# Graph network layer on one core: the transposed one-hots are built by VectorE from slot numbers read back through DRAM, not turned by TensorE

## The chip, the cores and the metric

One core of one Trainium2 chip runs the whole program. The metric is the device time of one execution in microseconds (us). TensorE is PE, VectorE DVE, ScalarE ACT, GpSimd POOL, and SyncE SP; a weight load of TensorE is PEld.

## The reference, cut to what matters

```python
# x (3125, 64); src, dst (53125,), sorted by dst; edge_weight (53125, 1)
edge_in = concatenate([h[row], h[col], dist], axis=1)     # row = src, col = dst
e = silu(edge_in @ eW1 + eb1)
e = silu(e @ eW2 + eb2)                                   # (53125, 128)
agg = segment_sum(e, row, num_segments=3125)
out = silu(concatenate([h, agg], axis=1) @ nW1 + nb1) @ nW2 + nb2
result = layernorm(x + out)
```

## The kernel before, in words

**Two sides of an edge.** The nodes are split into 25 windows (node mod 25) of 125 nodes. For `row` the product `h @ eW1[0:64]` is held in SBUF as `p_table`, three bf16 parts for each window; rows 125 to 127 of it hold the weight row of `dist`. For `col` the product is a table in DRAM, `q_table`, of which POOL gathers rows.

**Sort.** The edges are sorted on the chip by window into tiles of 128 slots, 440 tiles in all. This is done in nine chunks (`LOAD`, L33): DVE counts (MATCH, SCAN, TOTAL, OFFSET, SUM, SLOTS), builds one-hots (`sort`, L1104) and PE adds them up in `sort_ps`. `read_sorted(k)` (READ) takes from PSUM the gather index `q_index` (L1145), the slot's node within its window `lo` (kept as `lo2`, L1160) and the edge weight in three bf16 parts.

**Groups.** Four tiles make a group; there are 110, one per step m of the main loops. For a group POOL issues four indirect DMAs (`q_rows`, L661), 128 rows of 512 bytes each, at most RING = 6 groups ahead of PE (`first_done(g - RING)`), and waits at a chunk's first group (0, 6, 13, 23, 34, 47, 59, 72, 85) for that chunk's `index_ready`. DVE builds the one-hot `hot` [slot, node in window] (`one_hots`, L1172), ACT puts the weight parts in its last three columns (`place_weights`, L525), PE turns it with four transposes (`turn`, L774) into `turn_ps`, and ACT copies it to `hotT` (`turned`, L538). `first_layer` transposes the gathered rows into `pre_ps` and adds `p_table[window] x hotT` (16 matmuls); ACT applies silu (L544); `second_layer` (9 matmuls, L669 like all of `mm`) and silu (L550) follow. `segment` multiplies by an f32 copy of `hot` (`convert`, L530) into the one bank `seg_ps`, and DVE adds the four results to `agg` at the window's place (`add_segments`, L1187).

**Order of the work.** It is written by hand: `plan()` fills VECTOR and TENSOR, tables of sort parts by step m. PE does in step m `first_layer(m)`, `second_layer(m - 2)`, `turn(m + 2)`, `segment(m - 4)`, then the TENSOR parts. DVE does `one_hots(m + 3)`, `add_segments(m - 5)`, then the VECTOR parts; READ of chunks 1, 2, 3 stands at steps 2, 9 and 19. From step 99 (`TIGHT`) on the layers of one group follow each other more closely, and the node stage and the layer norm are woven in behind them. Each engine runs its list in order.

The two lists, as the code has them:

```python
for m in range(GROUPS):                 # VectorE
    if m + 3 < GROUPS:
        one_hots(m + 3)
    if 5 <= m <= TIGHT:
        add_segments(m - 5)
...
if g == 0 or chunk_of(g) != chunk_of(g - 1):      # GpSimd
    pool.wait_ge(index_ready, chunk_of(g) + 1)
if g >= RING:
    pool.wait_ge(*first_done(g - RING))
```

Of the kernel before, what the change touches and what calls it, by code (L numbers as in the profile page):

```python
# [6 lines left out]
BF16 = mybir.dt.bfloat16  # L7
# [8 lines left out]
LO = 125  # L16
# [38 lines left out]
HOT_RING = 5  # L55

SORTS = 3
TURNED = 3
# [12 lines left out]

def batches(k):
    return [(a, min(BATCH, LOAD[k] - a)) for a in range(0, LOAD[k], BATCH)]


MATCH, SCAN, TOTAL, OFFSET, SUM, SLOTS, DEST, WINDOW, SORT, READ, CARRY, CLOSE, ENCODE, NODES_OF, NODE_X, RESIDUAL = (
    "match", "scan", "total", "offset", "sum", "slots", "dest", "window", "sort", "read", "carry", "close", "encode",
    "nodes_of", "node_x", "residual")
# [9 lines left out]
def sorts(k, hots, steps):  # L88

    for i, (v, t) in enumerate(zip(hots, steps)):  # L90
        at(VECTOR, v, (SORT, k, i))
        at(TENSOR, t, (SORT, k, i))
        HOT_STEP.append(v)
    assert len(hots) == len(steps) == len(batches(k))


HOT_STEP = [-1] * len(batches(0))


def plan():  # L100
# [50 lines left out]
    for i in range(4):  # L151
        at(VECTOR, 85 + 2 * i, (RESIDUAL, 0, i))

# [6 lines left out]
CARRY_AT = {s + 1: k for s, parts in TENSOR.items() for name, k, i in parts if name == CARRY}  # L160

SORT_STEP = [-1] * len(batches(0)) + [s for s in sorted(TENSOR) for name, k, i in TENSOR[s] if name == SORT]

SIGNALLED = [n for n, s in enumerate(SORT_STEP) if s < 0 or n + SORTS < len(HOT_STEP) and HOT_STEP[n + SORTS] < s + 2]
# [36 lines left out]
def build(nc, x, src, dst, edge_weight, eW1, eb1, eW2, eb2, nW1, nb1, nW2, nb2, out):  # L201
    with ExitStack() as ctx:
# [6 lines left out]
        def sem(name):  # L209
# [3 lines left out]

        iota_i = sb("iota_i", [128, 512], I32)
# [8 lines left out]
        four_p = sb("four_p", [128, 1])  # L223
        ident_f = sb("ident_f", [128, 128])
# [72 lines left out]
        w_parts = sb("w_parts", [128, TABLE, SPLITS], BF16)  # L297
# [5 lines left out]
        hot = sb("hot", [128, HOT_RING, GT, 128], BF16)  # L303
        hot32 = sb("hot32", [128, 4, GT, LO])
        hotT = sb("hotT", [128, TURNED, GT * 128], BF16)
# [12 lines left out]
        turn_ps = ps("turn_ps", [128, 512])  # L318
        hotT_ps = turn_ps[:, 0:256].bitcast(BF16)
        restT_ps = turn_ps[0:V * WIN, 256:320].bitcast(BF16)  # L320
        flat_ps = [t[:].rearrange("p v c -> p (v c)") for t in sort_ps]
        earlier_ps = [t[0:EP, 0:WIN] for t in flat_ps]
# [6 lines left out]
        seg_ps = ps("seg_ps", [128, 512])  # L329
        y_banks = [e_ps[1], turn_ps, pre_ps[0], e_ps[0], turn_ps, pre_ps[0]]  # L330
# [6 lines left out]
                 "totals_ready offsets_ready dest_ready dests_ready upto_ready window_ready window_read rest_ready restT_ready "  # L337
                 "to_ready hots_ready sort_mm sorted_ready index_ready sort_read w_split w_full w_parted "
                 "hot_ready w_placed hotT_ps_ready hotT_ready hot32_ready step_ready pre_ready h1_ready e_ready e2_ready seg_ready "
# [4 lines left out]
         totals_ready, offsets_ready, dest_ready, dests_ready, upto_ready, window_ready, window_read, rest_ready, restT_ready,  # L344
         to_ready, hots_ready, sort_mm, sorted_ready, index_ready, sort_read, w_split, w_full, w_parted,
         hot_ready, w_placed, hotT_ps_ready, hotT_ready, hot32_ready, step_ready, pre_ready, h1_ready, e_ready, e2_ready, seg_ready,
         agg_added, agg_whole, hx_ps_ready, hx_ready, x_centred, hid_ps_ready, hid_summed, hid_ready, y_ready, y_read, ln_var, ln_squares, ln_sd, ln_done, out_stored) = (
            sem(n) for n in names)
        rows_in = [sem(f"rows_in{i}") for i in range(RING)]

# [13 lines left out]
        def turn_done(g):  # L364
            return (hotT_ps_ready, g + 1) if g < 2 else (step_ready, g - 1) if g - 2 <= TIGHT else (hotT_ps_ready, g - TIGHT)
# [14 lines left out]
        def _(sp):  # L380
# [32 lines left out]

            for i, (b0, b1) in enumerate(LAST_SPLIT):
# [7 lines left out]
        def _(act):  # L422
# [28 lines left out]
            def split_weights(k):  # L451

                n, c = FULL[k], COLS[k]
                bank = sort_ps[k % 2]
                act.wait_ge(sort_read, k + 1)
                where = [(starts(k) if k else 0, n, slice(0, n))]
                if k == CHUNKS - 1:
                    where.append((FLUSH, WIN, slice(n, c)))
                parts = [bank[:, 0, :], w_rest[:, 1, :], w_rest[:, 2, :]]
                for s in range(SPLITS):  # L460
                    if s == 1:
                        act.wait_ge(w_split, k + 1)
                    for t0, size, cols in where:
                        if cols.start:

                            last.then_inc(w_full, 1)
                            act.wait_ge(w_full, s + 1)
                        last = A.activation(table(w_parts, t0, size, SPLITS)[:, :, s], parts[s][:, cols], ACT.Copy)
                    if s == 0 and k < CHUNKS - 1:
                        A.activation(rest[:], bank[:, :, n:n + WIN], ACT.Copy).then_inc(rest_ready, 1)  # L470
                last.then_inc(w_parted, 1)

            def starts(k):
                return nc.values_load_multi_w_load_instructions(
                    queue_i[0:1, k:k + 1], engines=(ENG.Activation,), min_val=0, max_val=EP * COL0[k] // SLOT,
                    skip_runtime_bounds_check_because="no more full tiles than edges / 128")[1][0]
# [36 lines left out]
            for i in range(2, len(PARTS)):  # L513
                copy_part(i)
                if i == 7:
                    split_weights(0)
# [796 lines left out]
```

## Time and profile before

| | |
|---|---|
| median of 3 runs | 663.32 us (661.84 to 664.51) |
| the profiled execution, own time | 666.91 us |
| its span | 665.1 us |
| mean granted TensorE clock | 0.958 of full |
| busy | PE 594.8, PEld 473.7, DVE 480.7, ACT 307.3, POOL 460.2 us |

The rows that follow are from that one execution, with times from the start of its span. Busy time of POOL is the time in which it writes the descriptors of a gather, not the time in which the data moves. The engines overlap, so their sums say nothing by themselves; what matters is which engine others wait for.

### The profile page before, as it was taken

How to read it: one execution, taken by the hardware profiler on the slowest of the kernel's cores; microseconds unless marked ns; L12 is line 12 of the kernel's file. 1: busy time of each engine (PE TensorE's matmuls, PEld its weight loads, DVE VectorE, ACT ScalarE, POOL GpSimd, SP SyncE). 2: the span in 40 equal slices, each digit the busy share in tenths (PEclk: the TensorE clock that was granted, in tenths of full speed). 3: DMA queues.
4: the chain of work that ended last, by engine and by line, in shares of the span. 5: the costliest groups of instructions: out<-in, count | busy, mean ns of one | idle time of the engine just before them, and what ended most of it. 6: DMA issues, size and time to landing. Idle time of an engine off the chain costs nothing.

```text
span 665.1 us, 15562 instructions
## 1 busy us (share of the span) xinstructions
PE 594.8 (89%) x4815; PEld 473.7 (71%) x4815; DVE 480.7 (72%) x1582; ACT 307.3 (46%) x707; POOL 460.2 (69%) x459
## 2 busy tenths in 40 slices
PE   5887889978989999898999899989999999879995
PEld 3455677856778878676777787768878777768774
DVE  5988999999998898969786887697744433224355
ACT  6533533533545464444444354444446444544555
POOL 2027777777577777877777777777777777777730
PEclk9898989979999999999999899998989899989998
DMA  4301111111121111111112111111111121128621
GB/s 110 102 11 48 50 49 51 51 49 41 36 53 49 49 53 49 46 53 48 51 46 54 48 49 48 49 50 53 48 53 53 48 57 49 54 54 47 60 34 50
DMA packets 17077, 34.15 MB, mean 51 GB/s; under 512 B 8118, under 2 KB 9335, under 8 KB 17000
## 3 DMA queue, kind: packets, MB, share of 16 engines
q0 software_dynamic: 14080, 28.86, 19.0%
q1 hardware_dynamic: 2478, 3.36, 1.8%
q10 hardware_dynamic: 442, 0.93, 0.5%
q8 instruction: 45, 0.74, 0.5%
q14 instruction: 32, 0.26, 0.1%
HBM read 30.67 MB, written 2.40 MB: 50 GB/s over the span
## 4 chain that ended last, share of the span: by engine, by line
POOL 48%; DVE 20%; issue 17%; PE 10%; DMA 4%; DVEq 1%; ACTq 0%; POOLq 0%
POOL q_rows L661 48%; DVE load_hot L1126 5%; DMA q_rows<-q_table,q_index 3%; PE pre_ps L669 3%; PE e_ps L669 3%; PE sort_ps L669 2%; DVE agg L1187 1%; DVE row_hot L1122 1%; PE seg_ps L669 1%; DVE col_hot L1121 1%; DVE count L987 1%; DVE place L1022 1%; DVE slot L1027 1%; DVE hot L1172 1%; DVE place L1026 1%
## 5 line engine op out<-in xcount | busy, mean ns | idle before, releaser
L661 POOL DMA_INDIRECT q_rows<-q_table,q_index x440 | 456.6, 1038 | 179.0 <-issue 131.4
L1187 DVE TENSOR_TENSOR agg<-agg,seg_ps 128x125 f32 x416 | 93.7, 281 | 121.9 <-PE seg_ps L669 119.3
L538 ACT ACTIVATE hotT<-turn_ps 128x512 bf16<-128x512 bf16 x110 | 65.5, 596 | 250.5 <-PE seg_ps L669 244.1
L669 PE MATMUL pre_ps<-hotT,p_table 128*128 128x128 bf16 x1320 | 154.2, 223 | 0.2
L669 PE MATMUL pre_ps<-ident_f,q_rows 128*128 128x128 f32 x440 | 126.4, 287 | 27.0 <-DMA q_rows<-q_table,q_index 25.8
L669 PE MATMUL seg_ps<-hot,e 128*128 128x125 f32 x880 | 127.7, 290 | 15.3 <-DVE agg L1187 15.3
L669 PEld LDWEIGHTS pre_ps<-hotT,p_table 128*128 x1320 | 121.7, 99 | 21.0 <-issue 2.2
L669 PE MATMUL e_ps<-w_sb,h 128*128 128x128 f32 x880 | 132.2, 295 | 0.0
L669 PEld LDWEIGHTS e_ps<-w_sb,h 128*128 128x128 f32 x880 | 110.7, 197 | 25.7 <-issue 25.7
L669 PEld LDWEIGHTS seg_ps<-hot,e 128*128 128x128 f32 x880 | 112.2, 200 | 17.9 <-issue 17.3
L1126 DVE TENSOR_TENSOR load_hot<-col_hot,load 125x600 bf16<-125x600 bf16 (+9 forms) x296 | 109.8, 432 | 0.0
L669 PEld LDWEIGHTS pre_ps<-ident_f,q_rows 128*128 128x128 f32 x440 | 63.2, 144 | 42.8 <-DMA q_rows<-q_table,q_index 38.5
L669 PE MATMUL sort_ps<-load_hot,row_hot 125*128 125x400 bf16 (+4 forms) x425 | 83.3, 336 | 5.3 <-DVE load_hot L1126 3.6
L544 ACT ACTIVATE h<-pre_ps,eb_sb 128x512 f32<-128x512 f32 x110 | 75.2, 684 | 13.6 <-PE pre_ps L669 13.6
L550 ACT ACTIVATE e<-e_ps 128x512 f32<-128x512 f32 x110 | 66.0, 600 | 10.5 <-PE e_ps L669 10.5
L530 ACT ACTIVATE hot<-hot 128x500 f32<-128x500 bf16 x110 | 69.2, 629 | 0.0
L669 PEld LDWEIGHTS sort_ps<-load_hot,row_hot 125*128 125x128 bf16 x425 | 42.6, 102 | 30.0 <-DVE load_hot L1126 6.1
L1172 DVE TENSOR_TENSOR hot<-iota_b,lo 128x512 bf16<-128x512 bf16 x110 | 45.8, 418 | 21.7 <-ACT hot L530 21.1
L774 PE MATMUL turn_ps<-ident_b,hot 128*128 128x128 bf16 x440 | 43.7, 223 | 1.4 <-ACT hot L525 1.4
L669 PE MATMUL e_ps<-b_rows,ones 3*128 3x512 bf16 x110 | 43.0, 391 | 0.0
L1122 DVE TENSOR_TENSOR row_hot<-iota_b,row 125x768 bf16<-125x768 bf16 (+2 forms) x74 | 39.6, 535 | 0.0
L774 PEld LDWEIGHTS turn_ps<-ident_b,hot 128*128 128x128 bf16 x440 | 34.3, 101 | 3.2 <-ACT hot L525 1.0
(184 smaller groups left out, 467.1 us busy)
## 6 DMA issues: line engine op xcount, KB each, us to landing
q_rows<-q_table,q_index POOLq DMA_INDIRECT x440, 2.6
q_table<-q_in_sb SPq DMA_DIRECT2D x1, 784.0 KB
x_sb<-in_x_dram ACTq DMA_DIRECT2D x1, 700.0 KB
q_table<-q_in_sb SPq DMA_DIRECT2D x1, 616.0 KB
out_dram<-x_sb SPq DMA_DIRECT2D x1, 364.0 KB
out_dram<-x_sb SPq DMA_DIRECT2D x1, 224.0 KB
w_in<-in_edge_weight_dram SPq DMA_DIRECT2D x1, 185.9 KB
dst_i<-in_dst_dram SPq DMA_DIRECT2D x1, 185.9 KB
```

The lines of the kernel that those rows point to most:

```text
L530: A.activation(hot32[:, g % 4], hot[:, g % HOT_RING, :, 0:LO], ACT.Copy).then_inc(hot32_ready, 1)
L538: A.activation(hotT[:, g % TURNED, :], hotT_ps, ACT.Copy).then_inc(hotT_ready, 1)
L544: A.activation(h1[:, m % 2, :], pre_ps[m % 2][:], ACT.Silu, bias=eb1_sb[:, 0:1]).then_inc(h1_ready, 1)
L550: A.activation(e2[:, m % 2, :], e_ps[m % 2][:], ACT.Silu).then_inc(e2_ready, 1)
L661: P.indirect_dma_start(q_rows[:, g % RING, j, :], None, q_table, bass.IndirectOffsetOnAxis(ap=q_index[:, GT * g + j:GT * g + j + 1], axis= ...
L669: return nc.tensor.matmul(o, lhsT, rhs, start=start, stop=stop, **kw)
L774: last = nc.tensor.transpose(hotT_ps[:, j * 128:(j + 1) * 128], hot[:, g % HOT_RING, j, :], ident_b[:])
L987: scanned[k, i + 1] = mark(D.tensor_tensor_scan(count[:, a:b], ones[0:EP, 0:1].to_broadcast([EP, b - a]), in_win[:, a:b], 0.0, ALU.mult, A ...
L1122: D.tensor_tensor(pairs(row_hot[:, q, 0:m, :]), iota(SLOT), each(row2[:, a:a + m, :], SLOT), ALU.is_equal).then_inc(hots_ready, 1)
L1126: D.tensor_tensor(pairs(load_hot[:, q, 0:m, v, 0:c]), pairs(col_hot[:, q, 0:m, 0:c]), each(load[:, c0:c0 + m, v, :], c), ALU.mult).then_in ...
L1172: D.tensor_tensor(pairs(hot[:, g % HOT_RING]), iota1_b[:].rearrange("p (a b) -> p a b", b=2).unsqueeze(1).to_broadcast([128, GT, 64, 2]), ...
L1187: D.tensor_tensor(o, o, seg_ps[:, j * LO:(j + 1) * LO], ALU.add).then_inc(agg_added, 1)
```

## The change

`turn`, `turned`, `place_weights` and the bank `turn_ps` go. After READ(k) ACT packs `lo` and the three weight parts of the chunk's tiles into `lay`; a new part LAY, one step after READ, has PE transpose the four planes into the chunk's sort bank and ACT copy them to `layT` [tile, plane, slot]. SP stores `layT` to a table in DRAM (`slot_table`) and, for each group, reads back the `lo` row to all 128 partitions (`lo_wide`) and the weight rows to partitions 125 to 127 of `hotT`, up to AHEAD = 6 groups ahead. DVE makes `hotT[0:125]` with one `tensor_scalar` per group (`one_hots_turned`). `hot` is 126 columns wide, a ring of 3, and is built in its own step. The freed bank is a second `seg_ps` up to step 99, and the add goes from step m + 5 to m + 6. Carried edges (CARRY) are turned in their own step.

```diff
+AHEAD = 6
+HOTS32 = 5
-HOT_RING = 5
-TURNED = 3
+    for s in list(VECTOR):
+        for name, k, i in VECTOR[s]:
+            if name == READ:
+                at(TENSOR, s + 1, (LAY, k, 0))
...
# SyncE
+            def store_slots(k):
+                n = FULL[k]
+                sp.wait_ge(layT_ready, k + 1)
...
+                sp.dma_start(by_tile[where], layT[0:n]).then_inc(lay_stored[k % 2], 16)
+                sp.wait_ge(lay_stored[k % 2], 16 * (k // 2 + 1))
...
+            for g in range(GROUPS):
+                if g == 0 or chunk_of(g) != chunk_of(g - 1):
+                    store_slots(chunk_of(g))
+                if g >= AHEAD:
+                    sp.wait_ge(*first_done(g - AHEAD))
+                    sp.wait_ge(hotT_ready, g - AHEAD + 1)
+                slots = slot_table[:, GT * g:GT * g + GT, :].rearrange("v t s -> v (t s)")
+                sp.dma_start(lo_wide[:, g % AHEAD, :], slots[0:1].to_broadcast([128, GT * SLOT])).then_inc(slots_in[g % AHEAD], 16)
+                sp.dma_start(hotT[LO:128, g % AHEAD, :], slots[1:1 + SPLITS]).then_inc(slots_in[g % AHEAD], 16)
# ScalarE
+                A.activation(lay[:, 1, 0:c], bank[:, 0, 0:c], ACT.Copy)
...
+                A.activation(lay[:, 0, 0:c], lo_i[:, 0:c], ACT.Copy)
+                A.activation(lay[:, 2:4, 0:c], w_rest[:, 1:3, 0:c], ACT.Copy).then_inc(w_parted, 1)
+            def turn_lay(k):
+                act.wait_ge(layT_ps_ready, k + 1)
...
+                A.activation(layT[0:laid(k)], layT_ps[k % 2][0:laid(k)], ACT.Copy).then_inc(layT_ready, 1)
-            def place_weights(g):
-            def turned(g):
...
-                if m <= TIGHT:
-                    place_weights(m + 3)
-                    turned(m + 2)
+                if m >= 1:
+                    convert(m - 1)
# TensorE
+                elif name == LAY:
+                    pe.wait_ge(w_parted, k + 1)
+                    if k:
+                        pe.wait_ge(restT_ready, k)
+                    for v in range(1 + SPLITS):
+                        last = nc.tensor.transpose(layT_ps[k % 2][0:laid(k), v, :], lay[:, v, 0:laid(k)], ident_b[:])
+                    last.then_inc(layT_ps_ready, 1)
-            def turn(g):
...
+                pe.wait_ge(slots_in[m % AHEAD], 32 * (m // AHEAD + 1))
...
-                if m >= 1:
+                if m >= TIGHT:
                     pe.wait_ge(agg_added, m * GT)
+                elif m >= 2:
+                    pe.wait_ge(agg_added, (m - 1) * GT)
-            p_parts(3)
+            p_parts(2)
+            part(LAY, 0, 0)
+            p_parts(1)
...
-                if m + 2 < GROUPS:
-                    last = turn(m + 2)
# VectorE
+            def one_hots_turned(g):
+                dve.wait_ge(slots_in[g % AHEAD], 32 * (g // AHEAD + 1))
+                D.tensor_scalar(hotT[0:LO, g % AHEAD, :], lo_wide[0:LO, g % AHEAD, :], next_p[0:LO, 0:1], None,
+                                ALU.is_equal).then_inc(hotT_ready, 1)
...
-            one_hots(0)
-            one_hots(1)
-            one_hots(2)
...
+                if name == OFFSET:
+                    one_hots_turned(0)
...
             for m in range(GROUPS):
-                if m + 3 < GROUPS:
-                    one_hots(m + 3)
-                if 5 <= m <= TIGHT:
+                if 6 <= m <= TIGHT:
+                    add_segments(m - 6)
+                if m + 1 < GROUPS:
+                    one_hots_turned(m + 1)
+                one_hots(m)
+                if m == TIGHT:
                     add_segments(m - 5)
```

## Rows read from the trace of the kernel before

**Rows 1.** Groups by form: busy us, mean ns, idle before and what ended it.

```profile
L661 POOL DMA_INDIRECT q_rows<-q_table,q_index x440 | 456.6, 1038 | 179.0 <-issue 131.4 <-DVE q_index L1145 45.4 <-PE seg_ps L669 1.5
```

**Rows 2.** Timeline of POOL: start, length, and the idle time before it.

```profile
45.37 1.11 POOL L661 DMA_INDIRECT q_rows<-q_table,q_index  x1 [40.51 <-DVE q_index L1145]
...
177.22 0.95 POOL L661 DMA_INDIRECT q_rows<-q_table,q_index  x1 [4.93 <-DVE q_index L1145]
...
639.49 0.95 POOL L661 DMA_INDIRECT q_rows<-q_table,q_index  x1 [0.31 <-issue]
```

**Rows 3.** Stretches: busy us (count) of PE, PEld, DVE, ACT, POOL; clock; DMA share.

```profile
45.00:177.00 132.00, 111.72 (x881) 87.11 (x880) 125.66 (x429) 56.28 (x135) 99.18 (x92) 0.92 0.17 47
177.00:640.00 463.00, 430.44 (x3667) 351.85 (x3666) 305.98 (x996) 214.58 (x484) 356.98 (x348) 0.97 0.23 51
62.00:177.00 115.00, 100.02 (x831) 79.36 (x832) 111.12 (x368) 51.15 (x119) 86.12 (x80) 0.93 0.17 48
593.00:640.00 47.00, 44.31 (x394) 37.05 (x394) 18.40 (x67) 25.48 (x52) 35.72 (x38) 1.00 0.61 54
```

**Rows 4.** Timeline of DVE and POOL around READ of chunks 0, 3 and 4.

```profile
46.10 1.15 DVE L1172 TENSOR_TENSOR hot<-iota_b,lo 128x512 bf16<-128x512 bf16 x3
...
87.53 0.42 DVE L1172 TENSOR_TENSOR hot<-iota_b,lo 128x512 bf16<-128x512 bf16 x1
...
175.93 0.88 DVE L1187 TENSOR_TENSOR agg<-agg,seg_ps 128x125 f32 x4
176.73 0.22 DVE L1145 TENSOR_SCALAR q_index<-sort_ps 128x69 int32 x1
...
228.75 0.23 DVE L1145 TENSOR_SCALAR q_index<-sort_ps 128x75 int32 x1
...
236.82 1.19 POOL L661 DMA_INDIRECT q_rows<-q_table,q_index  x1 [0.30 <-issue]
```

**Rows 5.** Groups by form; the third is a line's own view (min/median/max ns).

```profile
L1172 DVE TENSOR_TENSOR hot<-iota_b,lo 128x512 bf16<-128x512 bf16 x110 | 45.8, 418 | 21.7 <-ACT hot L530 21.1
L774 PE MATMUL turn_ps<-ident_b,hot 128*128 128x128 bf16 x440 | 43.7, 223 | 1.4 <-ACT hot L525 1.4
L1051 DVE TENSOR_SCALAR dest_hot<-iota_f,dest_col x8: 368/408/409, 57.6 to 441.7; 100x400 bf16<-100x400 f32 x5, 100x320 bf16<-100x320 f32 x1, 100x352 bf16<-100x352 f32 x1, 100x376 bf16<-100x376 f32 x1
L1187 DVE TENSOR_TENSOR agg<-agg,seg_ps 128x125 f32 x416 | 93.7, 281 | 121.9 <-PE seg_ps L669 119.3 <-DVE agg L1187 1.6
L1201 DVE TENSOR_TENSOR agg<-agg 128x500 f32<-128x500 f32 x6 | 4.0, 674 | 0.0
```

**Rows 6.** Chain that ended last, 634 to 640 us: start, length, what.

```profile
634.47 4.33 DMA q_rows<-q_table,q_index
...
638.85 1.18 PE pre_ps L669 x10
```

**Rows 7.** Timeline, DVE beside POOL, at 273 and at 374 us.

```profile
273.01 1.56 DVE L987 TENSOR_TENSOR_SCAN count<-ones,in_win 125x676 bf16<-125x676 f32 x1
...
273.07 2.25 POOL L661 DMA_INDIRECT q_rows<-q_table,q_index  x1 [0.31 <-issue]
...
373.85 0.95 POOL L661 DMA_INDIRECT q_rows<-q_table,q_index  x1 [0.30 <-issue]
...
374.42 0.40 DVE L1032 TENSOR_SCALAR tile<-slot 125x52 f32<-125x52 f32 x1
```

**Rows 8.** Landing times of two transfers, then timeline of ACT, DVE and PE.

```profile
q_rows<-q_table,q_index POOLq DMA_INDIRECT x440, 2.6
...
eb_sb<-in_L_gnn_eb_dram SPq DMA_DIRECT2D x1, 0.5 KB, 5.0
...
46.97 0.43 ACT L468 ACTIVATE w_parts<-w_rest 128x49 bf16<-128x49 f32 x2
...
54.86 0.13 DVE L1016 CAST queue_i<-queue_f 1x1 int32<-1x1 f32 x1
...
81.00 0.38 PE L669 MATMUL sort_ps<-total,ones 125*125 125x25 f32 x2
```

More of the change, by code:

```diff
@@ L69, in chunk_of, with laid @@
     return CHUNKS - 1
+def laid(k):
+    return COLS[k] if k == CHUNKS - 1 else FULL[k]
 def batches(k):
     return [(a, min(BATCH, LOAD[k] - a)) for a in range(0, LOAD[k], BATCH)]
-MATCH, SCAN, TOTAL, OFFSET, SUM, SLOTS, DEST, WINDOW, SORT, READ, CARRY, CLOSE, ENCODE, NODES_OF, NODE_X, RESIDUAL = (
+MATCH, SCAN, TOTAL, OFFSET, SUM, SLOTS, DEST, WINDOW, SORT, READ, CARRY, CLOSE, ENCODE, NODES_OF, NODE_X, RESIDUAL, LAY = (
     "match", "scan", "total", "offset", "sum", "slots", "dest", "window", "sort", "read", "carry", "close", "encode",
-    "nodes_of", "node_x", "residual")
+    "nodes_of", "node_x", "residual", "lay")
 VECTOR, TENSOR = {}, {}
@@ L349, in build @@
         rows_in = [sem(f"rows_in{i}") for i in range(RING)]
+        lay_stored = [sem(f"lay_stored{i}") for i in range(2)]
+        slots_in = [sem(f"slots_in{i}") for i in range(AHEAD)]
         HOTS = 1 + V
@@ L451, in split_weights @@
             def split_weights(k):
-                n, c = FULL[k], COLS[k]
+                n, c = FULL[k], laid(k)
                 bank = sort_ps[k % 2]
                 act.wait_ge(sort_read, k + 1)
[L456 to L476, printed above, removed]
+                if k:
+                    act.wait_ge(layT_ps_ready, k)
+                A.activation(lay[:, 1, 0:c], bank[:, 0, 0:c], ACT.Copy)
+                if k < CHUNKS - 1:
+                    A.activation(rest[:], bank[:, :, n:n + WIN], ACT.Copy).then_inc(rest_ready, 1)
@@ L605, in _ @@
                     silu2(m - 1)
-                if TIGHT < m < GROUPS - 2:
-                    turned(m + 2)
-                if TIGHT < m < GROUPS - 3:
-                    place_weights(m + 3)
-                convert(m)
+                for name, k, i in TENSOR.get(m, ()):
+                    if name == CARRY:
+                        turn_rest(k)
+                    elif name == LAY:
+                        turn_lay(k)
                 if m in CODED_STEP:
@@ L620, in _ @@
                     hidden(n)
+            convert(GROUPS - 1)
             silu2(GROUPS - 1)
@@ L767, in _ @@
                     p_parts(1)
-            def turn(g):
-                pe.wait_ge(w_placed, g + 1)
-                if g >= 1:
-                    pe.wait_ge(hotT_ready, g)
-                for j in range(GT):
-                    last = nc.tensor.transpose(hotT_ps[:, j * 128:(j + 1) * 128], hot[:, g % HOT_RING, j, :], ident_b[:])
-                if g in CARRY_AT:
-                    pe.wait_ge(rest_ready, CARRY_AT[g])
-                    last = nc.tensor.transpose(restT_ps, rest[:].rearrange("p v b -> p (v b)"), ident_b[:])
-                return last
             p_flat = p_table[:].rearrange("p b s f -> p (b s f)")
@@ L945, in _ @@
             mark(D.tensor_scalar(four_p[:], part_f[:], 4.0, None, ALU.mult))
+            mark(D.tensor_scalar(next_p[:], part_f[:], 1.0, None, ALU.add))
             dve.wait_ge(ident_ready, 1)
@@ L1106, in sort @@
                 if n >= SORTS:
[L1107 to L1110 removed]
+                    dve.wait_ge(sort_mm, n - SORTS + 1)
                 if i == 0:
```

141 lines of the change are left out of this document (68 added, 73 removed).

## The prediction, made before the change was run

> **What bounds the kernel now.** I read the group table first. POOL's gathers come 440 times at a mean of 1038 ns, and nearly all of POOL's other idle time is "issue", 0.3 us before each one; it waited for DVE's `q_index` 45.4 us and for PE 1.5 us in all [rows 1]. The timeline of POOL shows the consequence: an undisturbed gather takes 0.95 us plus 0.30 us of issue, so one starts every 1.25 us, back to back, from 45.37 us to the last at 639.49 us [rows 2]. 440 x 1.25 = 550 us of the 595 us between them is this floor. The table of stretches splits the rest: from 45 to 177 us 92 gathers, from 177 to 640 us 348 in 463 us, where 348 x 1.25 = 435 [rows 3]. So POOL's chain has four parts: a start at 45.4 us, the floor, one hole of 4.93 us before group 23 that ends with DVE's `q_index` of chunk 3 [rows 2], and gathers made longer, some 28 us of them behind 177 us. After the last gather 24.7 us are left. PE is busy 430 of 463 us in the long stretch [rows 3], yet POOL hardly ever waits for it. That makes PE, which the change relieves, the wrong engine for a gain.
>
> Before 177 us the bound is DVE. It is busy 125.66 of 132 us there [rows 3], and the hole shows that its READ(3) is what POOL gets last. Everything that DVE does ahead of READ(3) moves POOL's remaining 348 gathers one for one. Behind it there is room: the index of chunk 4 was written at 228.75 us and first used at 236.82, 8 us later [rows 4].
>
> **The sum, part by part.** It is made against the profiled execution (own time 666.91 us, span 665.1); that lies 3.6 us above the median, so I add the same difference to 663.32.
>
> *Turns leave PE and ACT.* 440 transposes go [rows 5], and with them ACT's copies. None is on POOL's chain: 0 us. The cover is POOL; without it PE's turns would be worth up to 43.7 us, their busy time. PE does run nearly without idle time at the end, 44.3 of 47 us from step 99 on [rows 3], so nine turns of 0.4 us might be cashed there. But group 108 started when its rows landed, 4.33 us after their issue at 634.47 [rows 6], so in that execution the turns give nothing. With the median landing of 2.6 us [rows 8] the rows were in at 637.1 and the gain is capped at 1.8 us. `convert(m - 1)`, 0.63 us, now stands ahead of `silu1(m)` on ACT and can cost a few tenths in those steps. I take -1.0 (-1.8 to +1.0).
>
> *DVE ahead of READ(3).* Out go three early one-hots (1.15 us in all at 46.10, less the 0.08 by which such instructions overlap: 1.07 [rows 4]) and one group of adds, since the add moves a step back (0.80 us from 175.93 to 176.73, and some 0.2 of address loads, so 1.0 [rows 4]); the narrower `hot` saves 21 x 0.005 = 0.1. In come 21 turned compares, groups 0 to 20. No row shows a bf16 `tensor_scalar` of this width. The f32 one costs 0.368 us for 320 elements and 0.408 for 400, 0.5 ns an element; an f32 `tensor_tensor` costs 0.281 for 125 and 0.674 for 500, 1.05 ns, and a bf16 one 0.418 for 512 [rows 5], so bf16 halves it there. If it halves the 0.5 too, the compare lasts about 0.15 + 512 x 0.26 ns = 0.28 us, with a pitch of 0.22, as these instructions overlap. If it does not, the pitch is 0.36, that of the one-hot; at the f32 pair's rate it is 0.62. The lower end is 0.10, the pitch of the smallest ones. There is a surcharge: a small `tensor_scalar` that starts in the second half of a gather is held until the gather ends (0.40 us at 374.42 instead of 0.18, ending with the gather at 374.80 [rows 7]). For a third of the starts by some 0.2 us that is +0.07. So 21 x 0.29 = 6.1 us. Together 6.1 - 1.07 - 1.0 - 0.1 = +3.9 us (0 to +11). From 62 to 177 us DVE is busy 111.1 of 115 us [rows 3], the rest being short gaps between its dependent instructions; it cannot absorb it.
>
> *The round trip through DRAM.* It is three links: LAY on PE and ACT (some 1 us), the store, the load. A gather lands after 2.6 us, a small load of SP after 5.0 [rows 8]; I take 2.5, since the queue is empty here. For group 0: parts ready on ACT at 47.4, turned by 48.6, store in by 51.1, load by 53.9 with its issue. DVE comes to `one_hots_turned(0)`, behind OFFSET(1), at 55.0 - 1.07 = 53.9 us [rows 8]. For group 6: LAY(1) waits in PE's step 3 behind OFFSET(2), which ended at 81.4 [rows 8], so with ACT's copy it is done at 82.4, stored by 85, loaded by 87.8; DVE arrives at step 5 at about 87.9 (87.53 before [rows 4]). Both are close, both ahead of READ(3). I take +0.5 us; with landings of 5 us it would be twice 5 (0 to +10). Groups 13 and later have 2 us and more. Behind READ(3) a DVE held back is covered by the 8 and more us that POOL's index has in hand.
>
> *Contention on POOL.* Gathers get longer when a DVE instruction with two SBUF inputs covers their first tenth: a scan from 273.01 to 274.57 us made the gather at 273.07 take 2.25 us [rows 7]. The one-hot does this too when it straddles a start. The chance of being hit and the length lost both grow with duration, so a compare of 0.28 us costs about 0.28 x 0.28 / (2 x 1.25) = 0.03 us; over 87 later groups 2.7, less when it runs in the harmless middle, where the present phase would put it: in quiet stretches the one-hot follows the adds, and these come 0.3 us earlier once the turn is gone. I take +1.5. Ends: 0 (never hit) and 87 x 0.28 = +24 (always). The Trainium skill has a rule that speaks against the change here. By the Trainium skill, SBUF — State Buffer, section Who interferes with whom, `tensor_scalar` in a 2-port mode takes the port pair that it shares with GpSimd for its whole duration, and descriptor generation stops meanwhile, while `tensor_tensor` takes just the read side. By it the new compare could stop a gather anywhere, up to the upper end; rows 7 so far show the reverse order, DVE held by the gather.
>
> *New queue traffic.* SP gets 220 loads and 10 stores; it has nothing else between its q_table store and the output, and the loads run six groups (30 us) ahead. They end before the last gathers. DMA is 17 to 23% busy up to 640 us [rows 3]. 0 us; if that cover went, rows would land later and the tail would grow by that lateness, 1 or 2 us.
>
> Sum: 3.9 + 0.5 + 1.5 - 1.0 = +4.9 us, so **668.2 us**, 0.7% above the median of before.
>
> **The rivals.** (a) *Hidden anyway, no change.* POOL is the bound and the DVE prefix grows by 1 to 2 us, since the compare has 0.15 us of pitch and is never held; the tail gives 1.8. For: the size of the compare is inferred. Against: even 0.22 x 21 leaves +2.5. Time 663.3 + 1.0 + 0.5 + 0.5 - 1.8 = 663.5. (b) *Faster, by the phase of DVE against POOL.* Behind 177 us 28 us of lengthened gathers hang on which DVE instruction covers a gather's start [rows 3, 7]. The change shifts every phase; with a third of it gone the time is 668.2 - 1.5 - 9.4 = 657.3 (a third of 28 is 9.4). It decides from 6.7 us of relief on. Against: the long instructions (scans, sums, the sorts' products) stay, and their number times length does not depend on phase. (c) *The new compare blocks POOL*, at nine tenths of the groups: 87 x 0.9 x 0.28 - 1.5 = +20, 688.6. Against: it needs a fixed bad phase. (d) *The round trip is slow*, 5 us a leg: +10 - 0.5, 677.7. That PE's relief is not what it says is excluded: the instructions are gone.
>
> **How the numbers follow.** A measurement of this kernel can tell about 0.5%, 3.3 us, from no change. Forecast 0.45 (two thirds of it, 0.37, beyond +3.3 and 0.08 within); (a) 0.29; (b) 0.12; (c) 0.07; (d) 0.07. Slower: 0.37 + 0.07 + 0.07 = 0.51; faster 0.12 + 0.01 = 0.13; within 0.36. The range leaves out (c) and the far parts of (b) and (d): 660 to 677.
>
> **What would show it.** Right: POOL still starts a gather every 1.25 us, nearly no wait for PE; the hole before group 23 grows from 4.9 us to about 9; PE's busy time falls by about 44 us and its waits for rows grow; the compare is a row of about 0.28 us x110; group 0 starts on PE near 61 us, 2 to 3 us sooner. Wrong: a hole that is unchanged or gone, POOL's mean per gather away from 1038 ns by over 20 ns, or a first gather that does not start at 45.4 us.

## The result, and the profile after

The changed kernel takes 668.67 us (median of 13 runs, 663.64 to 671.52), the kernel before 663.32 us (13 runs, 661.55 to 666.77) on the same chip: ratio 1.0069 (1.0043 to 1.0094), 5.35 us slower. The profiled execution of the changed kernel took 668.57 us by its own time, close to its median, with a span of 666.3 us; that of before lay 3.6 us above its median. So the two traces differ by only 1.7 us, and I use them for where things moved, and the medians for how much.

The groups by form; the first answers to [rows 1], the next two to the one-hot of [rows 5].

```profile
L677 POOL DMA_INDIRECT q_rows<-q_table,q_index x440 | 454.1, 1032 | 182.5 <-issue 130.8 <-DVE q_index L1158 49.0 <-PE seg_ps L685 2.7
...
L1191 DVE TENSOR_SCALAR hotT<-lo_wide,next_p 125x512 bf16<-125x512 bf16 x110 | 39.9, 363 | 10.9 <-DMA hotT<-slot_table 10.7
...
L1184 DVE TENSOR_TENSOR hot<-iota_b,lo 128x504 bf16<-128x504 bf16 x110 | 45.6, 414 | 0.0
```

The gathers are as many and on average 6 ns shorter; waits for DVE's `q_index` grew from 45.4 to 49.0 us. The compare is there 110 times at a mean of 363 ns. The timeline of POOL (start, length, idle before it) answers to [rows 2].

```profile
45.51 1.11 POOL L677 DMA_INDIRECT q_rows<-q_table,q_index  x1 [40.58 <-DVE q_index L1158]
...
181.94 0.94 POOL L677 DMA_INDIRECT q_rows<-q_table,q_index  x1 [8.43 <-DVE q_index L1158]
...
640.61 0.94 POOL L677 DMA_INDIRECT q_rows<-q_table,q_index  x1 [0.30 <-issue]
```

Same start, and group 23 comes at 181.94 us where it came at 177.22: the hole before it grew from 4.93 to 8.43 us. From there to the last gather POOL takes 458.7 us where it took 462.3. The stretches, as in [rows 3]:

```profile
45.00:177.00 132.00, 104.38 (x776) 79.14 (x775) 124.06 (x433) 41.74 (x91) 100.25 (x92) 0.92 0.26 72
177.00:640.00 463.00, 419.31 (x3357) 340.10 (x3356) 329.55 (x1101) 163.29 (x313) 352.60 (x347) 0.95 0.34 77
62.00:177.00 115.00, 93.42 (x721) 71.94 (x722) 109.53 (x371) 36.03 (x75) 87.42 (x80) 0.91 0.25 68
593.00:640.00 47.00, 42.70 (x344) 35.59 (x343) 19.79 (x74) 17.87 (x32) 35.73 (x38) 0.96 0.67 71
```

PE lost 7 us of work in the first stretch and 11 in the second, and POOL's chain got no shorter by it. DVE gained 23.6 us in the second, under POOL's cover. Around READ(3), where [rows 4] had adds and then `q_index`, the timeline of DVE now reads

```profile
180.07 0.88 DVE L1204 TENSOR_TENSOR agg<-agg,seg_ps 128x125 f32 x4
180.86 0.35 DVE L1191 TENSOR_SCALAR hotT<-lo_wide,next_p 125x512 bf16<-125x512 bf16 x1
181.12 0.41 DVE L1184 TENSOR_TENSOR hot<-iota_b,lo 128x504 bf16<-128x504 bf16 x1
181.46 0.22 DVE L1158 TENSOR_SCALAR q_index<-sort_ps 128x69 int32 x1
```

The compare (0.35 us) and the one-hot stand between the adds and READ(3). The chain that ended last answers to [rows 6]:

```profile
620.32 7.04 DMA q_rows<-q_table,q_index
627.36 0.04 issue
627.40 1.74 PE pre_ps L685 x16
629.14 1.03 PE seg_ps L685 x8
630.17 1.41 PE e_ps L685 x9
```

It leaves POOL at 620.32 us with a landing of 7.04 us and then runs on PE alone. Waits: engine, line, what it waited for, total us, times, longest.

```profile
DVE q_index L1158 <- PE sort_ps L685: 14.2, 5, 4.2
...
PE pre_ps L685 <- DMA q_rows<-q_table,q_index: 39.8, 30, 2.8
...
DVE hotT L1191 <- DMA hotT<-slot_table: 10.7, 4, 8.5
```

PE waits 39.8 us for rows (25.8 before): time that the turns freed on PE became waiting. DVE waits 10.7 us for slots read back, in four places, one of them ahead of READ(3), and 14.2 us for the sort's matmuls at its READs, all of it behind READ(3), as the rows above show none there.

### The profile page after: what moved, and what is told of

The parts are those of the page before. It is cut to its first block, busy times and chain, and to the rows that moved or that the text cites. A ratio compares the mean times of both kernels' runs of the same rounds, so it can differ in the third digit from the quotient of the medians.

```text
span 666.3 us, 14906 instructions
## 1 busy us (share of the span) xinstructions
PE 576.9 (87%) x4411; PEld 453.9 (68%) x4411; DVE 503.8 (76%) x1693; ACT 242.3 (36%) x493; POOL 457.8 (69%) x459
## 4 chain that ended last, share of the span: by engine, by line
POOL 39%; DVE 23%; PE 18%; issue 14%; DMA 5%; DVEq 1%; SPq 0%; ACT 0%; ACTq 0%; POOLq 0%
POOL q_rows L677 39%; PE e_ps L685 6%; PE pre_ps L685 5%; DVE load_hot L1139 5%; PE seg_ps L685 4%; DMA q_rows<-q_table,q_index 3%; PE sort_ps L685 3%; DVE row_hot L1135 2%; DVE agg L1204 2%; DVE col_hot L1134 1%; DVE count L1003 1%; DVE slot L1043 1%; DVE place L1042 1%; DMA x_sb<-in_x_dram 1%; DVE hot L1184 1%
## 5 line engine op out<-in xcount | busy, mean ns | idle before, releaser
L685 PE MATMUL pre_ps<-ident_f,q_rows 128*128 128x128 f32 x440 | 128.0, 291 | 41.9 <-DMA q_rows<-q_table,q_index 39.8
L685 PE MATMUL pre_ps<-hotT,p_table 128*128 128x128 bf16 x1320 | 156.5, 226 | 0.1
L685 PE MATMUL seg_ps<-hot,e 128*128 128x125 f32 x880 | 125.4, 289 | 16.6 <-DVE agg L1204 16.2
L685 PE MATMUL e_ps<-w_sb,h 128*128 128x128 f32 x880 | 135.4, 300 | 0.0
L685 PEld LDWEIGHTS e_ps<-w_sb,h 128*128 128x128 f32 x880 | 113.7, 202 | 26.7 <-issue 26.7
L685 PEld LDWEIGHTS seg_ps<-hot,e 128*128 128x128 f32 x880 | 114.9, 204 | 19.5 <-issue 18.7
L1191 DVE TENSOR_SCALAR hotT<-lo_wide,next_p 125x512 bf16<-125x512 bf16 x110 | 39.9, 363 | 10.9 <-DMA hotT<-slot_table 10.7
L1184 DVE TENSOR_TENSOR hot<-iota_b,lo 128x504 bf16<-128x504 bf16 x110 | 45.6, 414 | 0.0
L1134 DVE TENSOR_TENSOR col_hot<-iota_b,col 125x600 bf16<-125x600 bf16 (+8 forms) x74 | 32.0, 433 | 0.5
L1003 DVE TENSOR_TENSOR_SCAN count<-ones,in_win 125x676 bf16<-125x676 f32 (+9 forms) x18 | 24.7, 1380 | 0.1
```

The lines of the kernel that those rows point to most:

```text
L685: return nc.tensor.matmul(o, lhsT, rhs, start=start, stop=stop, **kw)
L1003: scanned[k, i + 1] = mark(D.tensor_tensor_scan(count[:, a:b], ones[0:EP, 0:1].to_broadcast([EP, b - a]), in_win[:, a:b], 0.0, ALU.mult, A ...
L1134: made = mark(D.tensor_tensor(pairs(col_hot[:, q, 0:m, 0:c]), iota(c), each(col2[:, a:a + m, :], c), ALU.is_equal))
L1184: D.tensor_tensor(pairs(hot[:, g % 3]), iota1_b[:].rearrange("p (a b) -> p a b", b=2)[:, 0:63].unsqueeze(1).to_broadcast([128, GT, 63, 2]) ...
L1191: D.tensor_scalar(hotT[0:LO, g % AHEAD, :], lo_wide[0:LO, g % AHEAD, :], next_p[0:LO, 0:1], None, ALU.is_equal).then_inc(hotT_ready, 1)
```

## The experiments

All ratios are to the kernel before, run on the same chip; where two kernels are compared, the difference of their ratios is taken times 663.3 us. The "lengthening" of the gathers is their summed length from group 23 on, less 348 times 0.945 us, the length of an undisturbed one: 28.5 us in the profile of before (357.41 us), 25.0 us after (353.86 us). It varies from one profile to the next even where the order of DVE's work is the same up to the last chunk: the run `spread_before` below has 26.3 us, and `spread_after`, `pe_load_back` and `store_twice`, all with the changed kernel's order, have 25.1, 24.7 and 26.1. So a difference of 2 us between two profiles tells nothing. The "prefix" is what stands between POOL's first gather and group 23, set by DVE's list up to READ(3).

**The compare ahead of READ(3), twice.** One edit of the changed kernel, the copy going to a tile that is free then:

```diff
+                if 0 <= g <= 20:
+                    dve.wait_ge(spare_done, g - 0)
+                    D.tensor_scalar(spare, lo_wide[0:LO, g % AHEAD, :], next_p[0:LO, 0:1], None,
+                                    ALU.is_equal).then_inc(spare_done, 1)
```

> The changed kernel with the turned compare of groups 0 to 20 done twice, the extra one into a spare tile: 21 more compares, all ahead of READ of chunk 3. The theory that what DVE does ahead of READ(3) moves the later gathers one for one expects 21 x 0.28 = 5.8 us more than the changed kernel (674.5 against 668.7, ratio to before 1.016), and a hole before group 23 of about 14 us instead of 8.4. The rival that the change costs through longer gathers at every group expects no more than 21/110 of 5.3 us, 1 us (669.7), with the hole unchanged.

Measured: 675.04 us, ratio 1.0166 (1.0138 to 1.0193); 6.4 us above the changed kernel for 21 compares, 0.31 each. In POOL's timeline the wait shows at group 13 as well:

```profile
121.67 0.94 POOL L679 DMA_INDIRECT q_rows<-q_table,q_index  x1 [5.62 <-DVE q_index L1160]
...
190.07 0.94 POOL L679 DMA_INDIRECT q_rows<-q_table,q_index  x1 [1.42 <-DVE q_index L1160]
```

From the first gather to group 23 it is 143.2 us where it was 136.4, so DVE's work ahead of READ(3) passes into the time one for one, as the forecast had it; the difference between 0.31 and 0.28 us for a compare is within the noise. The sign that was named for it, a hole of 14 us before group 23, failed: the two holes together are 7.0 us, less than the one of 8.43. The gathers ahead of group 23 filled the rest, since they are 8.4 us longer in all (three of them take 6.26, 5.46 and 4.18 us). Those did not delay anything that DVE had not delayed already, but a hole is not a measure of how late READ(3) is.

**The compare behind READ(3), twice.** The same edit for groups 21 to 108.

> The changed kernel with the turned compare of groups 21 to 108 done twice, the extra one into a spare tile: 88 more compares, 24.6 us of DVE, all behind what POOL waits for. The theory expects them to be hidden but for longer gathers: 0.03 us for each, 0 to +3 us (668.7 to 671.7). The rival that a compare in a 2-port mode stops the writing of descriptors expects up to 0.35 us for each, up to +30 us, and a mean gather of well over 1032 ns.

Measured: 682.38 us, ratio 1.0276 (1.0247 to 1.0306), 13.7 us above the changed kernel. That is far more than the theory's 3; it lies within the wide range of the rival (up to 30), and so does the mean gather of 1061 ns, so what decides between them is which instructions the longer gathers meet. The hole before group 23 is the same 8.45 us; the 348 gathers behind it are busy for 365.8 us, so the lengthening is 37 us and not 25:

```profile
184.00:656.00 472.00, 426.21 (x3328) 344.24 (x3327) 350.37 (x1178) 162.81 (x311) 365.78 (x348) 0.93 0.32 76
```

I share the lengthening of each gather among the DVE instructions that run beside it. The 176 compares get 1.4 us of the 37, the products of the sort (`load_hot`) 12.8 where they had 2.6 after. So a compare that is added behind group 23 does cost 0.16 us on average, but for the most part by moving other instructions, those with two SBUF inputs, onto the starts of gathers.

By the Trainium skill, SBUF — State Buffer, section Who interferes with whom, a `tensor_scalar` in a 2-port mode and GpSimd lock each other out of a port pair, the first to issue keeping it for its whole length, and an instruction with two SBUF inputs contends with GpSimd's reads. This trace agrees with both in kind. A compare that runs over a gather's start holds it:

```profile
195.95 0.35 DVE L1199 TENSOR_SCALAR hotT<-lo_wide,next_p 125x512 bf16<-125x512 bf16 x1
196.08 1.03 POOL L679 DMA_INDIRECT q_rows<-q_table,q_index  x1 [0.30 <-issue]
196.21 0.41 DVE L1186 TENSOR_TENSOR hot<-iota_b,lo 128x504 bf16<-128x504 bf16 x1
```

The compare ends 0.22 us behind the gather's start, and the gather is 0.08 us longer than 0.945; the one-hot that starts behind it adds nothing. Of the gathers behind group 23, 27 start 0.09 us or more after such a compare did, with over 0.125 us of it left, and each is longer by what is left beyond 0.125, 0.14 us at most, 2.1 us in all; 8 that start less than 0.09 us after it are not longer. So the compare does hold POOL, but seldom and for little. The reverse is seen too: of 19 compares that start 0.47 to 0.68 us into a gather, 17 are held until about 0.12 us behind its end and last 0.39 to 0.58 us. That the compare runs in a 2-port mode is not shown here.

**PE's load put back.** The bias matmul of the second layer is done twice, a group of 110 that takes 44.0 us in the changed kernel's profile.

```diff
+                mm(e_ps[m % 2][:], ones3[:], b2_rows[:].rearrange("p j f -> p (j f)"), True, True)
                 mm(e_ps[m % 2][:], ones3[:], b2_rows[:].rearrange("p j f -> p (j f)"), True, False)
```

> The changed kernel with the bias matmul of the second layer (3 rows, 512 columns, 0.40 us) done twice per group, so PE gets back the 44 us that the turns took. The theory that POOL is the bound expects 0 to +1.5 us (668.7 to 670.2), and the waits of PE for gathered rows shorter by most of what is added. The rival that PE's relief is part of the time, so that without it the change would have cost far more, expects +10 us or more.

Measured: 669.1 us, ratio 1.0075 (1.0049 to 1.0102), the time of the changed kernel. In the stretch from 177 to 640 us PE is busy 9.5 us more (the second matmul overlaps the first in part):

```profile
177.00:640.00 463.00, 428.78 (x3444) 335.75 (x3442) 329.33 (x1101) 162.74 (x312) 352.35 (x347) 0.96 0.33 77
```

and in the waits PE's for rows fall from 39.8 us to 28.2:

```profile
PE pre_ps L685 <- DMA q_rows<-q_table,q_index: 28.2, 24, 2.7
```

What PE was relieved of is worth nothing as long as POOL sets the pace.

**The round trip, one leg longer.** SP stores `layT` twice, one after the other.

```diff
+                sp.dma_start(by_tile[where], layT[0:n]).then_inc(extra_stored, 16)
+                sp.wait_ge(extra_stored, 16 * (k + 1))
                 sp.dma_start(by_tile[where], layT[0:n]).then_inc(lay_stored[k % 2], 16)
```

> The changed kernel with each chunk's store of slots made twice, one after the other, so each chunk's round trip through DRAM is one store longer (some 2.5 us). By the theory only chunks 0 and 1 have no room: DVE waits about 2 us more at the turned one-hot of group 0 and again 2 to 3 us at that of group 6, both ahead of READ(3), so +3 to +5 us (671.7 to 673.7), and the hole before group 23 grows by as much. If the round trip is covered as it is, with room, nothing changes (668.7); if it is late at every chunk, +20 us.

Measured: 672.78 us, ratio 1.0104 (1.0066 to 1.0141), 2.3 us above the changed kernel, below the 3 to 5 that the theory gave, and by these intervals not clear of no change. The profile, of the longest of the six runs, shows the effect: from the first gather to group 23 it is 138.9 us where it was 136.4. DVE's waits for slots grow to 23.7 us in 8, and POOL's timeline has two holes:

```profile
120.45 0.94 POOL L680 DMA_INDIRECT q_rows<-q_table,q_index  x1 [0.85 <-DVE q_index L1161]
...
185.50 0.94 POOL L680 DMA_INDIRECT q_rows<-q_table,q_index  x1 [9.70 <-DVE q_index L1161]
```

So the round trip has little slack: a leg more cost the prefix 2.5 us in that profile. A shorter one was not tried; at most it would give back the 0.83 us that DVE waits at group 6.

**Chunk 4 out of the way of READ(3).** Both kernels, with chunk 4's counting and sorting, which stood partly ahead of READ(3), in steps 19 to 29:

```diff
-    for k in range(4, CHUNKS):
+    at(VECTOR, 19, (MATCH, 4, 0), (SCAN, 4, 0))
+    at(VECTOR, 20, (SCAN, 4, 1), (TOTAL, 4, 0))
...
+    sorts(4, [22, 23, 24, 24, 25, 26, 27, 28, 28], [23, 24, 25, 25, 26, 27, 28, 29, 29])
+    at(TENSOR, 29, (CLOSE, 4, 0))
+    at(VECTOR, 30, (READ, 4, 0))
+    for k in range(5, CHUNKS):
```

> The kernel before, with one edit of DVE's and PE's order: chunk 4's count and sort (MATCH, SCAN, TOTAL, OFFSET, SUM, SLOTS, WINDOW, the sort parts) stand behind READ(3), in steps 19 to 29, where they stood in steps 13 to 20, partly ahead of it. Theory: before 177 us DVE's work ahead of READ(3) sets the time, so READ(3) comes some 10 us or more earlier, the hole of 4.9 us before group 23 closes, POOL's chain has no hole left, and the time falls by nearly the hole: about 659 us, ratio 0.993 (0.990 to 0.996). Rival: READ(4) now is what POOL waits for at group 34 (POOL would come there near 232 us), or the long DVE instructions moved there lengthen gathers: 662 to 666.

> The kernel after with the same edit as in late4_before. Theory: the change costs its 5.3 us through DVE's work ahead of READ(3) and through nothing else, so with that stretch unloaded the hole of 8.4 us before group 23 closes too and the time is 660 to 661 us; the difference between the two kernels with chunk 4 late is 0 to 2 us, where it was 5.3. Rival (the round trip or the compare costs all along): the difference stays at 4 to 6 us, this kernel near 664. A hole that moves to group 34 shows as a wait for q_index near 233 us.

Measured: before with the edit 659.14 us, ratio 0.9916 (0.9892 to 0.9939); after with it 661.19 us, 0.9950 (0.9928 to 0.9971). The first is what the theory gave. The two are 2.3 us apart, where they were 4.6 by the same reckoning. POOL's timeline of the latter still shows two waits:

```profile
171.81 0.94 POOL L689 DMA_INDIRECT q_rows<-q_table,q_index  x1 [0.80 <-DVE q_index L1170]
...
236.53 0.94 POOL L689 DMA_INDIRECT q_rows<-q_table,q_index  x1 [2.91 <-DVE q_index L1170]
```

and DVE's timeline what the second hangs on:

```profile
236.03 0.23 DVE L1170 TENSOR_SCALAR q_index<-sort_ps 128x75 int32 x1 [3.95 <-PE sort_ps L697]
```

The 0.80 us before group 23 and the 2.91 us before group 34 are more than what is left between the two kernels; the second comes since READ(4) itself waits 3.95 us for PE's last sort matmuls. A later experiment takes this up. The lengthening is 30.9 us in the first and 28.6 in the second, each in a profile that lies 2 to 3 us above its kernel's median.

**Empty slots that all name row 0.** In both kernels the packets of the gathers get slow near the end: those of 4096 bytes take a median of 1.34 us (before) from 600 to 610 us, against 0.21 up to 600. The stretches of before show it as DMA share (the last but one number):

```profile
600.00:610.00 10.00, 10.00 (x97) 9.05 (x97) 4.26 (x18) 4.85 (x10) 7.62 (x8) 1.00 0.92 45
610.00:620.00 10.00, 9.03 (x81) 7.42 (x80) 2.88 (x13) 5.78 (x13) 7.56 (x9) 1.00 0.86 59
620.00:635.00 15.00, 14.87 (x137) 12.45 (x136) 6.87 (x23) 7.74 (x16) 11.34 (x13) 1.00 0.51 56
```

The columns are those of [rows 3]. The edit gives an empty slot of the flush tiles the row of its partition number; its one-hot row is zero, so it adds nothing.

```diff
+                    if cols.start:
+                        then(ins)
+                        then(D.scalar_tensor_tensor(low_i[:, cols], bits[1][:, cols], 0.0,
+                                                    part_i[:, 0:1].to_broadcast([128, size]), ALU.is_equal, ALU.mult))
+                        ins = D.tensor_tensor(q_index[:, at], q_index[:, at], low_i[:, cols], ALU.add)
```

> The kernel before, where the empty slots of the flush tiles (the last 25 tiles, groups 103 and on), which all name row 0 of q_table, name the row of their partition number instead; their one-hot row is zero, so nothing they bring is added. Theory: the packets of POOL's gathers that took 1.0 to 1.5 us between 600 and 620 us, against 0.21 before, were slow since many descriptors read one row. Then they stay at 0.2 to 0.3 us, gathers land 2.6 us after issue, and the time falls by 0 to 3 us (about 661.5, ratio 0.997), since the rows of the last groups land while PE is still busy. Rival: the slow packets come from the other traffic of the end (the node stage) and stay as they are; ratio 1.000.

> The kernel after with the same edit as in spread_before. Theory: packets at 0.2 to 0.3 us at the end here too; the last gather was issued 24.8 us before the end and landed late, so the time falls by 0 to 3 us, to about 666.5 (ratio to the kernel before 1.004, against 1.007 without the edit). Rival: slot rows of SP, read to 128 partitions each, are what slows the end, in which case the packets stay slow and the ratio stays at 1.007.

Measured: 663.27 us, ratio 0.9989 (0.9974 to 1.0005), and 665.01 us, ratio 1.0021 (1.0003 to 1.0040). Before with the edit:

```profile
600.00:610.00 10.00, 9.92 (x89) 8.30 (x88) 3.32 (x15) 6.15 (x14) 7.56 (x9) 1.00 0.88 39
610.00:620.00 10.00, 9.30 (x92) 8.06 (x92) 3.70 (x14) 5.35 (x11) 7.56 (x9) 1.00 0.25 74
620.00:635.00 15.00, 14.34 (x118) 11.07 (x117) 6.05 (x19) 7.92 (x16) 11.65 (x12) 1.00 0.18 50
```

From 610 us on the share falls to 0.25 and 0.18; from 600 to 610 it stays at 0.88, which the theory had not foreseen: the last chunk's ordinary tiles have empty slots too. The stretch from the last gather to the end fell from 24.7 and 24.8 us to 22.9 in both. For the kernel before the interval takes in no change; the changed kernel gained 3.2 us by the ratios.

**READ(4) one step sooner, then both edits in both kernels.** The sort parts of chunk 4 move one step up, CLOSE to PE's step 28 and READ(4) to DVE's 29; the spreading is extended to all slots of the last chunk.

```diff
-    sorts(4, [22, 23, 24, 24, 25, 26, 27, 28, 28], [23, 24, 25, 25, 26, 27, 28, 29, 29])
-    at(TENSOR, 29, (CLOSE, 4, 0))
-    at(VECTOR, 30, (READ, 4, 0))
+    sorts(4, [22, 23, 23, 24, 25, 25, 26, 27, 27], [23, 24, 24, 25, 26, 26, 27, 28, 28])
+    at(TENSOR, 28, (CLOSE, 4, 0))
+    at(VECTOR, 29, (READ, 4, 0))
...
+                    index, shift = w_i, 0
+                    mark(D.tensor_scalar(w_i[:, 0:c], bits[1][:, 0:c], 16, 0xFFF,
+                                         ALU.logical_shift_right, ALU.bitwise_and))
+                    then(D.scalar_tensor_tensor(low_i[:, 0:c], bits[1][:, 0:c], 0.0,
+                                                part_i[:, 0:1].to_broadcast([128, c]), ALU.is_equal, ALU.mult))
+                    then(D.tensor_tensor(w_i[:, 0:c], w_i[:, 0:c], low_i[:, 0:c], ALU.add))
```

> late4_after with chunk 4's last sort parts, CLOSE and READ(4) one step earlier (READ at DVE's step 29, not 30). In late4_after POOL waited 2.9 us at group 34 for READ(4), and READ(4) had waited 4.0 us for PE's last sort matmuls. Theory: with READ(4) some 5 us sooner that wait is gone and the time is 658 to 660 us, ratio 0.992, the same as late4_before (659.1); then nothing of the change's 5.3 us is left once DVE has room ahead of both READs. Rival: a rest of 2 us or more stays, from the round trip or from longer gathers: 661, ratio 0.995.

> sooner_after, and every empty slot of the last chunk (not of the flush tiles alone) names the row of its partition number in place of row 0. Theory: the slow packets between 600 and 610 us, which stayed in spread_after, were empty slots of the last chunk's ordinary tiles; they come down to 0.2 to 0.3 us, and with the shorter tail (1.7 us in the two spread runs) the time is 656 to 658.5 us, ratio 0.989. Rival: the packets from 600 to 610 us stay above 1 us; then the tail is that of spread_after, and the time 657 to 659.

> The kernel before with both edits of both_after (chunk 4 behind READ(3) and one step sooner, empty slots of the last chunk spread). Theory: 656 to 658 us, ratio 0.989, within 1.5 us of both_after: which of the two ways makes the turned one-hots is then of no account, since POOL's chain of 440 gathers sets both. Rival: both_before stays 2 us or more ahead of both_after.

Measured: the changed kernel with READ(4) sooner 656.92 us, ratio 0.9890 (0.9866 to 0.9914); with both edits 654.22 us, 0.9853 (0.9821 to 0.9885); the kernel before with both edits 658.36 us, 0.9919 (0.9892 to 0.9945). The first has no wait left at group 34 and is faster than both its theory (658 to 660) and its rival; the second is below its range as well. The lengthening is 22.2 us in the first where `late4_after` has 28.6, some 26 if its profile's 2.3 us above the median lie there, though only parts of one chunk moved by one step. With both edits the packets of 4096 bytes are at 0.19 to 0.21 us to the end, as the DMA share shows:

```profile
600.00:610.00 10.00, 10.00 (x98) 8.87 (x96) 3.67 (x15) 6.54 (x14) 7.54 (x8) 1.00 0.18 54
610.00:620.00 10.00, 8.97 (x84) 7.39 (x81) 3.60 (x13) 5.36 (x11) 7.84 (x8) 1.00 0.17 52
```

Both theories on the pair were wrong, though: the changed kernel is now 4.4 us *faster* than the kernel before with the same edits (0.9853 against 0.9919; the two intervals just fail to overlap). Its gathers are shorter (busy us and mean ns of all 440, first the changed kernel with both edits, then the kernel before with them):

```profile
L689 POOL DMA_INDIRECT q_rows<-q_table,q_index x440 | 449.3, 1021 | 174.5 <-issue 132.0 <-DVE q_index L1178 41.0 <-PE seg_ps L697 1.5
```

```profile
L673 POOL DMA_INDIRECT q_rows<-q_table,q_index x440 | 453.7, 1031 | 174.9 <-issue 131.0 <-DVE q_index L1165 41.7 <-PE seg_ps L681 2.1
```

In the lengthening that is 22.3 against 28.0 us.

**The add one step sooner.** What in the change shortens gathers? The last kernel is the one with READ(4) sooner, with the adds where they were before the change.

```diff
-                if 6 <= m <= TIGHT:
-                    add_segments(m - 6)
+                if 5 <= m <= TIGHT:
+                    add_segments(m - 5)
...
                 if m == TIGHT:
-                    add_segments(m - 5)
```

> sooner_after with the adds of the segments in DVE's step m + 5 again, not m + 6 (the second bank stays). Behind group 23 the gathers of the after kernels are made longer by 22 to 25 us in all, those of the kernels before by 26 to 31 us. Theory 1: the later add moves DVE's phase against POOL, and that is where the 4 to 6 us come from; with the add one step sooner the lengthening is back at 27 us or more and the time 5 us higher, 661 to 662, ratio 0.996. Theory 2: the gain comes from what the turned one-hots took away (the one-hot no longer waits for ACT to free its buffer); then the lengthening stays at 22 to 24 us and the time at 656 to 658, ratio 0.989 to 0.991; DVE has one more group of adds ahead of READ(3), which waits for PE there anyway.

Measured: 660.55 us, ratio 0.9964 (0.9946 to 0.9983), 4.9 us above the same kernel with the later add. That is theory 1, for this arrangement. The stretch from group 23 to the last gather in both, the kernel with the later add first:

```profile
173.10:630.10 457.00, 413.46 (x3345) 336.95 (x3345) 334.81 (x1112) 162.94 (x311) 351.09 (x348) 0.96 0.33 78
```

```profile
171.80:634.00 462.20, 412.91 (x3348) 333.49 (x3347) 333.92 (x1105) 163.93 (x312) 356.35 (x348) 0.96 0.33 77
```

The same 348 gathers and nearly the same work on every engine (DVE 334.8 and 333.9 us), but POOL is busy 356.35 us and not 351.09, and the stretch lasts 5.2 us longer. No gather waits for DVE's `q_index` in either behind the first. Only the point at which DVE starts its work in a step differs, and with it which instruction meets the start of a gather: 34 gathers are longer than 1.2 us with the sooner add, 18 with the later one, and `load_hot` accounts for 5.3 us against 2.1. The later add does not bring a short lengthening by itself: `late4_after` has it too, and there it is 26 to 28.6 us.

## Why the prediction was right

The forecast was 668.2 us, slower by 0.7%, within 660 to 677; the measurement is 668.67. The place was right, and the main term; two terms were off and made up for each other.

*Turns leave PE and ACT: 0, and the tail -1.0.* Right for POOL's chain: putting PE's load back changed nothing. The tail, from the end of the last gather on, did not shrink (24.66 before, 24.75 us after), since the landing at its start was 7.04 us where I had 4.33 and hoped for 2.6; the cause of those landings (row 0) was not in the forecast. Busy PE fell by 17.9 us, not 44: I had taken the sum of the turns' durations for busy time, though they overlap with the matmuls around them.

*DVE ahead of READ(3): +3.9.* Measured from the READ of chunk 0 to that of chunk 3, by the distance from each DVE instruction's start to the next one's: 21 compares 0.278 each, +5.8 (forecast 6.1); 20 one-hots of 0.330 for 23 of 0.376, -2.05 (forecast -1.17; four of the 23 were followed by a gap, 0.56 to 0.58 us to the next start, three of them before the adds, which now stand in front of the one-hot); fewer adds -1.5 (forecast -1.0). That is +2.3 where the forecast has +3.9. The compare itself lasts 0.348 us in the median and not 0.28: I took 0.15 us as its fixed part, where the f32 rows give 0.368 - 320 x 0.0005 = 0.21 [rows 5]. Of the surcharge of 0.07 for being held little showed: three of the 21 last 0.43 to 0.46 us and cost 0.1 us more each, 0.01 on the average. So the sum of the two, 0.29, was near by luck.

*The round trip: +0.5.* DVE waited 0.83 us for slots at group 6. Three gaps of 0.59 us stand before adds whose addresses are loaded late; they came with the new order and were not in the forecast. With these 2.6 us, and -0.2 for all else, the prefix comes to +4.7 us, which is the move of group 23 (177.22 to 181.94). The doubled store shows that this term was small with little to spare.

*Contention: +1.5.* This term failed in sign in the profiles, -3.5 us (28.5 to 25.0), but the profile of before was of a long run, and against the 26.3 us of `spread_before` it is about -1. The whole change costs 4.6 us by the ratio and 5.35 by the medians, and less the prefix of 4.7 that leaves -0.1 to +0.6 for all else. The forecast counted what the compare itself does to a gather, and that part was too dear: behind group 23 the changed kernel has 7 gathers that start under a compare long enough to hold them, 0.5 us in all. What moves the time is the phase of the other instructions. That was rival (b). With room ahead of both READs the change is 4.4 us ahead (`both_after` against `both_before`), and there the later add is worth 4.9 us; in `late4_after`, with the same add, the lengthening is not short.

*Rivals.* (a), hidden, failed with the prefix at +4.7. (b), faster by phase, did not come out in the change as made, but its mechanism is real, at some six tenths of its size (28.0 us of lengthening against 22.3, and 27.5 with the sooner add against 22.2, a fall of 5 to 6 us where it had 9.4). (c), the compare blocks POOL at nine tenths of the groups, did not happen: it holds 7 gathers behind group 23, 0.5 us in all. (d), a slow round trip, did not happen; it is near, as the store done twice shows.

*The signs* came as named: a gather every 1.25 us, the first at 45.51 us, a mean 6 ns from the old one, a hole of 8.43 us for about 9, group 0 on PE at 61.96 us for 61, more waiting for rows. PE's busy time and the compare's 363 ns (forecast 280) did not.

*What stays open.* Why the lengthening differs between two arrangements was read from which instructions lie on the starts of gathers, one profile each. How much of the 5.35 us of the medians is phase can't be read from one profile each. And a phase can't be planned from these rows: it was found, not computed.

## What to carry to other kernels

Relieving an engine that waits for another gives that much more waiting; the price of the relief is paid on the engine that carries it, and it is paid at once when that engine's prefix feeds the bound. Ask first what stands ahead of the last thing that the bound waits for: here moving one chunk's sort behind READ(3) gave 5.6 us to the kernel before and 7.9 to the changed one, 11.9 with READ(4) sooner, and the change itself turned from a loss of 5 us to a gain of 4. And where a descriptor-writing engine runs at a fixed pitch beside DVE, try the order of DVE's work at one or two places: one step of the adds was worth 5 us at equal work, in one arrangement.

## What the runs showed of the hardware

A gather whose descriptors name one row many times is slow: packets of 4096 bytes took 1.34 us in the median instead of 0.21, landings up to 7.0 us instead of 2.6. With the empty slots of the last chunk pointed to different rows the packets were at 0.19 to 0.21 us to the end and the stretch behind the last gather 1.8 us shorter. SP's loads of one 1 KB row to 128 partitions did not show this: their packets stayed at 46 ns in the median.

A bf16 `tensor_scalar` of 125x512 took 0.348 us in the median, 0.278 us from its start to the next one's; a bf16 `tensor_tensor` of 128x504 takes 0.414 in the mean and 0.330 from start to start.

A gather that starts under a DVE instruction with two SBUF inputs is held. In the changed kernel, behind group 23, 66 gathers started 0.1 us or more after a one-hot, a product or another `tensor_tensor` of the sort, with over 0.125 us of it left; 64 were longer by what was left beyond 0.125, within 0.02 us. Such instructions that follow each other without a gap hold it for the whole row of them, as this gather of the changed kernel, ahead of group 23:

```profile
69.78 4.44 POOL L677 DMA_INDIRECT q_rows<-q_table,q_index  x1 [0.30 <-issue]
69.96 1.35 DVE L1139 TENSOR_TENSOR load_hot<-col_hot,load 125x480 bf16<-125x480 bf16 x4
72.02 1.36 DVE L1139 TENSOR_TENSOR load_hot<-col_hot,load 125x480 bf16<-125x480 bf16 x4
```

This gather took 4.44 us where an undisturbed one takes 0.945; it ended 0.84 us behind the last of the products. The profile of before has none over 2.3 us.
